# A recurrence whose first warm step uses unscaled products

**Profile.** How to read it: one execution, slowest core, us unless ns; L and a number is a source line. 1 busy time by engine, 2 the same in 40 slices (tenths; PEclk the granted TensorE clock), 3 DMA queues, 4 the chain that set the end, 5 groups by cost and what they waited for, 6 DMA issues and landing times. The chain is left out here.

```text
span 410.3 us, 17480 instructions
## 1 busy us (share of the span) xinstructions
PE 383.6 (94%) x6813; PEld 317.5 (77%) x6813; DVE 283.1 (69%) x1286; ACT 284.3 (69%) x688; POOL 182.6 (45%) x292
## 2 busy tenths in 40 slices
PE   3899998799999999999988999999999989699996
PEld 2665665588888888888866888878888865499996
DVE  2753235379999999999985786777767999502334
ACT  2645556478888888888858567667676667466664
POOL 9495551445555555655275524325234486100000
PEclk9999999899999999999999999999999999999999
DMA  8975654776666666656500010010100138001234
GB/s 220 272 188 163 180 183 143 203 184 145 154 143 155 141 157 144 155 137 161 119 2 3 26 51 26 26 53 26 51 26 26 54 107 355 2 0 53 102 114 142
DMA packets 81090, 47.06 MB, mean 115 GB/s; under 512 B 22096, under 2 KB 76816, under 8 KB 80800
## 3 DMA queue, kind: packets, MB, share of 16 engines
q1 hardware_dynamic: 77952, 45.44, 40.0%
q0 software_dynamic: 1408, 0.71, 1.1%
q10 hardware_dynamic: 1696, 0.53, 0.5%
HBM read 29.34 MB, written 17.08 MB: 113 GB/s over the span
## 5 line engine op out<-in xcount | busy, mean ns | idle before, releaser
L259 ACT ACTIVATE x_place<-x_place 128x140 f32<-128x140 f32 x256 | 84.4, 402 | 19.6 <-DVE x_place L250 18.0
L250 DVE CUSTOM_DVE_ANT_0 x_place<-ps_s,bias_tab 128x140 f32<-128x140 f32 x256 | 59.6, 299 | 4.4 <-PE ps_s L239 4.4
L922 POOL TENSOR_SCALAR states<-states 128x512 f32<-128x512 f32 x15 | 22.4, 1495 | 63.8 <-ACT states L1254 63.8
L887 POOL COPY probs_rest<-x_place 128x80 f32<-128x80 f32 x64 | 16.4, 256 | 61.5 <-ACT x_place L259 61.5
L239 PE MATMUL ps_s<-k_now,q_now 32*32 32x140 f32 x2112 | 37.0, 290 | 0.0
L977 PE MATMUL ps_key<-ident,x_place 128*124 128x128 f32 x256 | 34.1, 277 | 1.1 <-PEq L344 1.1
L1006 PE MATMUL ps_o<-v_rest,rest_t 80*32 80x132 f32 x512 | 28.4, 284 | 4.8 <-issue 4.0
L1012 PE MATMUL ps_o<-v_main,main_t 124*32 124x33 f32 x2048 | 30.7, 196 | 0.0
L270 POOL COPY k_now<-key_place 128x700 f32<-128x700 f32 x32 | 24.7, 770 | 13.2 <-POOLq L344 13.2
L1012 PEld LDWEIGHTS ps_o<-v_main,main_t 124*32 124x32 f32 x2048 | 30.5, 110 | 0.0
L977 PEld LDWEIGHTS ps_key<-ident,x_place 128*124 128x124 f32 x256 | 29.5, 142 | 1.3 <-issue 1.2
(11 more groups left out here) (203 smaller groups left out, 1105.2 us busy)
## 6 DMA issues: line engine op xcount, KB each, us to landing
v_main<-v_windows SPq DMA_DIRECT2D x32, 528.0 KB, 4.0
v_windows<-value_place SPq DMA_DIRECT2D x32, 132.0 KB
res<-in_x SPq DMA_DIRECT2D x16, 256.0 KB, 5.3
t_map<-res SPq DMA_DIRECT2D x16, 256.0 KB, 2.3
chunked<-t_map SPq DMA_DIRECT2D x2, 2048.0 KB, 9.5
out<-res SPq DMA_DIRECT2D x7, 512.0 KB, 2.7
v_windows<-value_place SPq DMA_DIRECT2D x32, 99.0 KB
v_rest<-v_windows SPq DMA_DIRECT2D x128, 16.5 KB, 3.3
```

The source lines that it names most:

```text
L250: nc.vector.tensor_tensor_reduce(out=probs[:, n % 2, g, h, :], in0=ps_s[h][:, g * KEYS:(g + 1) * KEYS], in1=bias_tab[:, rows, g, h, :], sc ...
L259: last = nc.scalar.activation(probs[:, n % 2, g, h, :], probs[:, n % 2, g, h, :], ACT.Exp, bias=negmax[:, n % 2, g, h:h + 1], scale=-1.0)
L922: nc.gpsimd.tensor_scalar(expo[:, s, 0, :], expo[:, s, 0, :], 1.0, None, ALU.min)\
```

**Old kernel.**

| | us |
|---|---|
| median of 3 runs | 411.2 (410.19 to 412.38) |
| profiled execution, own time | 412.07 |
| span of its profile | 410.3 |
| TensorE busy | 383.6 (94%) |
| VectorE busy | 283.1 (69%) |
| ScalarE busy | 284.3 (69%) |
| GpSimd busy | 182.6 (45%) |

**Computes.**

```python
Wx = jnp.einsum('bti,hi->bth', x, W)
flat = Wx.reshape(B * T, H)
mean = jnp.mean(flat, axis=0)
var = jnp.var(flat, axis=0)
Wx = ((flat - mean) * jax.lax.rsqrt(var + BN_EPS) * gamma + beta).reshape(B, T, H)
Vt = V.T

def step(yt, wx_t):
    yt = jax.nn.sigmoid(wx_t + yt @ Vt)
    return (yt, yt)
y0 = jnp.zeros((B, H), dtype=Wx.dtype)
_, ys = jax.lax.scan(step, y0, jnp.swapaxes(Wx, 0, 1))
```

**Patch.** The products of the first warm step are made with the unscaled turned weights `ffn_wt`, directly behind the last statistics product. The `v_t` product of the first step, whose input is the constant 0.5, is a single column `ps_begin`, and is added to the bias; the scale `bscale * gamma` is applied by the sigmoid. Two products whose results nobody reads follow. VectorE computes `bshift` (its product) and `first_scale` ahead of `w_scaled`, and copies the turned weights instead of ScalarE. The second warm step is straight code on TensorE, and the loop runs the other ten in bodies of two steps instead of six.

```diff
-            UW, U = 6, 10
+            UW, U = 2, 10
...
                     product(NG - 2, 0)
                     product(NG - 1, 1)
-                    pe.wait_ge(bn_step, 4)
+
+                    pe.wait_ge(constants_set, 2)
+                    for b in range(B):
+                        nc.tensor.matmul(ps_r[b][0][:], ffn_wt, half(zn_t, L - WARM, b), start=True, stop=True)\
+                            .then_inc(warm_made[b], 1)
+                    nc.tensor.matmul(ps_begin, v_t, warm[:, 0, 0, 0:1], start=True, stop=True).then_inc(begin_made, 1)
+
+                    for i in range(2):
+                        nc.tensor.matmul(ps_a[0].rearrange("p t c -> p (t c)"), ffn_wt, zn_t[:, 0:2, :],
+                                         start=True, stop=True)
+                    pe.wait_ge(bn_step, 6)
                     nc.tensor.transpose(ps_wn, w_scaled[:], ident[:]).then_inc(wn_turned, 1)
...
                     pe.wait_ge(wn_ready, 1)
-                    pe.wait_ge(constants_set, 2)
-                    with pe.Fori(0, WARM // UW) as r:
+                    for b in range(B):
+                        state_step(b, 1, half(zn_t, L - WARM + 1, b), warm[:, b, 1, :], (warmed[b], 2), warm_made[b])
+                    with pe.Fori(1, WARM // UW) as r:
                         for u in range(UW):
...
                     nc.scalar.preload_act_table(ACT.Sigmoid)
-                    act.wait_ge(wn_turned, 1)
-                    nc.scalar.activation(wn_t[:], ps_wn, ACT.Copy).then_inc(wn_ready, 1)
-
-                    act.wait_ge(bn_step, 6)
-                    act.wait_ge(constants_set, 2)
+                    act.wait_ge(bn_step, 8)
...
                             to = warm[:, b, 1 - k % 2, :] if k < WARM - 1 else begun[:, b, 1:CH + 1]
-                            nc.scalar.activation(to, ps_r[b][k % 2][:], ACT.Sigmoid, bias=bshift[:])\
+                            scale, shift = (first_scale[:], first_shift[:]) if k == 0 else (1.0, bshift[:])
+                            nc.scalar.activation(to, ps_r[b][k % 2][:], ACT.Sigmoid, bias=shift, scale=scale)\
                                 .then_inc(warmed[b], 1)
...
                     nc.vector.reciprocal(bscale[:], bstd[:]).then_inc(bn_step, 1)
                     dve.wait_ge(bn_step, 3)
 
+                    nc.vector.scalar_tensor_tensor(out=bshift[:], in0=bmv[:, 0:1], scalar=bscale[:],
+                                                   in1=gamma_c[:], op0=ALU.mult, op1=ALU.mult).then_inc(bn_step, 1)
+                    nc.vector.tensor_tensor(first_scale[:], bscale[:], gamma_c[:], ALU.mult).then_inc(bn_step, 1)
                     nc.vector.tensor_scalar(w_scaled[:], weights1[:, 3, :], bscale[:], gamma_c[:],
                                             ALU.mult, ALU.mult)\
                         .then_inc(bn_step, 1)
-                    nc.vector.scalar_tensor_tensor(out=bshift[:], in0=bmv[:, 0:1], scalar=bscale[:],
-                                                   in1=gamma_c[:], op0=ALU.mult, op1=ALU.mult).then_inc(bn_step, 1)
-                    dve.wait_ge(bn_step, 5)
+                    dve.wait_ge(bn_step, 4)
                     nc.vector.tensor_tensor(bshift[:], beta_c[:], bshift[:], ALU.subtract).then_inc(bn_step, 1)
+                    dve.wait_ge(bn_step, 7)
+                    dve.wait_ge(begin_made, 1)
+                    nc.vector.tensor_tensor(first_shift[:], ps_begin, bshift[:], ALU.add).then_inc(bn_step, 1)
+                    dve.wait_ge(wn_turned, 1)
+                    nc.vector.tensor_copy(wn_t[:], ps_wn).then_inc(wn_ready, 1)
```

More of the change, by code:

```diff
@@ L723, in neighborhood_attention_linear_attention_rnn_kernel @@
             bshift = sb("bshift", [128, 1])
+            first_scale = sb("first_scale", [128, 1])
+            first_shift = sb("first_shift", [128, 1])
             begun = sb("begun", [128, B, CH + 1])
@@ L768, in neighborhood_attention_linear_attention_rnn_kernel @@
             ps_wn, ps_1 = ps_x[0][:, 0:C], ps_x[1]
+            ps_begin = ps_w[:, 1, 0:1]
+            assert WARM % 2 == 0
             one_set = sem("one_set")
@@ L832, in neighborhood_attention_linear_attention_rnn_kernel @@
             wn_turned = sem("wn_turned")
+            begin_made = sem("begin_made")
             wn_ready = sem("wn_ready")
```

**Outcome.** New time over old: 0.9951, so close to no change.

Over 20 runs of each kernel the changed one took 409.93 us (408.22 to 413.30), the one before 411.31 us (409.81 to 414.51). The ratio is 0.9951, with a 95% interval of 0.9932 to 0.9969: 1.3 to 2.8 us less. The two medians alone stand 1.4 us apart, inside that interval. The profiled execution took 410.82 us itself, with a span of 409.0 us against 410.3.

The account below looks back on a forecast made before the run. TensorE waits on small VectorE and ScalarE operations, then runs the recurrence without a break, so earlier savings reach the end one for one: -0.95 - 1.4 + 0.25 + 1.0 = -1.1 us, 410.1 us, between 408.7 and 411.6.

Parts of the forecast that it names:

- the main term: Recurrence start on TensorE: two idle products fill the wait until about 356.2 us, the clock stays full: -1.4 us.
- the two terms that were to be paid: Costs in the sum: turned weights about 0.25 us later, and four more warm-loop boundaries, +1.0 us.
- The first warm step off the path: Start of warm steps: products need no scaled weights, so two loop slots of 0.475 us leave the path: -0.95 us.
- The turned weights: VectorE ahead of the transpose: two 128x1 operations before w_scaled make the turned weights about 0.25 us later.
- The short loop: Warm loop, bodies of two steps instead of six: four more boundaries, entry included, at 0.25 us each: +1.0 us.
- the strongest way to a slower kernel: Clock still drops around the transpose, short boundaries cost twice the long one's: +1.3 us, 412.5 us; chance of slower 0.07.

**Why the prediction held in its range and missed in two of its terms.**

The forecast was 410.1 us, 1.1 us less than before; 409.93 us were measured, and by the ratio the kernel is 2.0 us faster (1.3 to 2.8). From the start of the last bn_stats (the last of the sixteen statistics operations on VectorE, which nothing of the change delays) to the last instruction the traces show 1.90 us less; the sizes below are counted in the same way, from one profile each. The direction, the main term and the range held. By that count the sum was 0.8 us too pessimistic, from the two terms that were to be paid: that 410.1 and 409.93 stand only 0.2 us apart is partly luck.

**The main cause is TensorE's clock.** The recurrence used to begin at half clock, behind 2.4 us in which TensorE had nothing to do and a further 0.9 us behind the transpose. The forecast was that two products nobody reads, placed in that wait, would keep the clock up and give back 1.4 us. The two products alone, in the kernel before, shortened that count from 55.34 us to 54.03 (1.31); the changed kernel without them took 54.80 us at its better profile against 53.44 with them (1.36), and 55.93 us in the other, where the half clock lasted 6.8 us instead of 3.4. All four profiles of kernels with the idle products show a clock of 1.00 at this place, all four without them show 0.50 for 3.4 to 6.8 us. The timed runs are too scattered to show this size: with the two products alone added, the ratio's interval (0.9940 to 1.0008) includes 1, and the changed kernel without them cannot be told from the one with them. The granted clock of these runs mostly points the same way: averaged over each whole run it was 0.987 for the kernel before (35 runs), 0.988 for the changed kernel without the two products (12 runs), 0.990 for the kernel before with them (12 runs) and 0.992 for the changed kernel (20 runs); but it was 0.990 too for the changed kernel with its warm loop written out (10 runs), which has the two products, since falls elsewhere are part of the average. For scale, 3.4 us at half clock lower such an average by 0.004. How often the clock falls at this place in executions without a profile is not known. The Trainium skill, page "TensorE: Matmul & The Clock Gate", Part 1, says that the gate has two states only, 1.2 and 2.4 GHz; the traces agree: stretches show 0.50 or 1.00, and values between only where a stretch holds a change.

**The first warm step off the path: forecast -0.95 us, read as -0.91.** The forecast was that the first warm step, made from unscaled products while the weights are still being turned, takes two slots of 0.475 us off the path. No run took this step back alone; the size comes from comparing two kernels at full clock. From the first product with the turned weights to the first real sigmoid (of the 32 steps whose states are kept) the kernel before with the idle products alone takes 12.36 us, one boundary of its warm loop among them (0.22 us, see below); the changed kernel with its warm loop written out takes 11.23 us. That leaves 12.36 - 0.22 - 11.23 = 0.91 us for the step.

**The turned weights, forecast 0.25 us late, were 0.31 us early.** This step failed. The first product that uses them stands 3.29 us behind the last bn_stats instead of 3.60. The forecast counted the two small operations now ahead of the weights' scaling, and they did cost 0.20 us: the transpose starts 2.58 us behind the last bn_stats instead of 2.38. But the copy behind the transpose had slack. On ScalarE it waited for the sigmoid's table load, which ends at 356.93 us, and started at 356.94; the forecast used the end of the load for the sigmoids and did not see that it also held the copy. VectorE's copy has no table to wait for and started 0.10 us earlier, counted from bn_stats, in spite of the later transpose. With the copy put back on ScalarE in the changed kernel it started at the end of the load again, and the kernel was 0.12 us longer. The Trainium skill, page "ScalarE: Activation LUTs", section "What ACT_TABLE_LOAD costs", gives about 1283 ns for the load; the traces agree with 1.28 us. It adds a drain of about 1380 ns, which these traces do not show: the load starts 0.02 us behind the square root, and the next copy 0.01 us behind the load.

The other 0.21 us of the 0.31 lie between the copy and the first product. In the kernel before, TensorE passes a second wait (long fulfilled) and enters its loop behind the wait for the turned weights, and the first product stands 0.55 us behind the start of the copy; it is 0.55 as well in the kernel before with the idle products, at full clock. With the second warm step as straight code it stands 0.34 us behind it, and 0.33 with the copy put back on ScalarE, so it is not the engine that copies. That leaves the second wait and the loop's entry; no run took them apart.

**The short loop: forecast +1.0 us, +0.66 in the traces.** That a boundary inside the loop costs time was right; the number of boundaries and the price were off. The forecast took four more boundaries at 0.25 us, the entry among them. With the changed kernel's warm loop written out the kernel was 0.88 us shorter, so each of its four inner boundaries costs 0.22 us, and there are three more of them than before: 0.66 us. The entry behind the straight step costs nothing that can be seen: the loop's first product follows at 358.83 us, 0.22 us behind the product at 358.61, like any other. The Trainium skill, page "Advanced Engine Details and Errata", section "Control Flow Timing", gives about 108 ns for a compare-and-branch and 51 ns for a branch; 0.16 us, the estimate from both, is below the 0.22 us measured for the whole turn.

Sum of what was found: -1.36 (clock) - 0.91 (step) - 0.10 (copy) - 0.21 (second wait and loop entry) + 0.66 (boundaries) = -1.92 us, against -1.90 for the whole change in the traces.

What was called the strongest way to a slower kernel did not come about. It had the clock fall all the same in the gap around the transpose, and each short boundary cost twice what the long one's did: the clock stayed at 1.00 in all four profiles with the idle products, and a short boundary shows the same 0.72 us between two sigmoids as the long one.

**What to carry to other kernels.**

Where TensorE waits on a chain of small operations and a latency-bound loop follows, look at the granted clock of the loop's first microseconds: filling the wait with products that delay nothing was worth twice as much in these traces as all the rest of the change together (1.3 to 1.4 us against 0.6). Before charging an added operation to the path, look at what its consumer really waited for: a table load had left the copy slack that swallowed the delay. And a hardware loop's short body is paid at each turn (0.22 us here), while its entry cost nothing once straight code stood between it and the wait that ends last.

**What the runs showed of the hardware that was not expected.**

- The half clock at the same place lasted 3.4 us in one profile of the changed kernel without the idle products, and 6.8 us in another, with the same instructions; and it began 3.2 us behind the last bn_stats in one profile of the kernel before, 4.8 us in the other. A single profile gives its price only to within about 1.1 us.
- The clock also falls elsewhere, differently in each execution. In the profile of the changed kernel it fell to half at about 14, 75 and 222 us for some microseconds each, in the first profile of the kernel before at about 77 us. The mean granted clock of the whole span was between 0.983 and 0.999 in the 20 runs of the changed kernel. The longest of them (413.30 us) had 0.988, the shortest (408.22 us) 0.996; this goes with the scatter of some 5 us between runs of one kernel, though no run shows how much of it is the clock's. It is why sizes of 0.1 to 1 us had to be counted from a common point in the traces.
